# A graph attention layer: gather as three 128-column products into one set of columns, row sums from a column of ones, one residual step, loops written out

### Which function is being tuned?

```python
e_0 = leaky_relu(einsum('bid,bjd->bij', h * a_0[:, 0], h), 0.2)   # h = x
scores = where(adj == 1, e_0, -9e15)
alpha = softmax(scores, axis=-1)
x = layernorm(x + einsum('bij,bjd->bid', alpha, h), axis=-1)
```

### What was edited?

The gather makes three products for each tile instead of two: high part of the probabilities against the high part of x with a column of ones (129 columns), high part against the rest of x (128), and rest against the high part with the ones (129). All three add into the same PSUM columns, and the 129th holds the row sum. The residual is then one DVE step, x times the row sum plus the gathered row, without a division; the normalisation carries the scale (its epsilon is multiplied by the squared sum). With that the reciprocals of the row sums, the bias step, the row-sum reading of the exponentials, the copy of x into a tile of its own (place_batch), the running maxima and the squares of x go. DVE's part in scaling and splitting the first graph's x goes to POOL and ACT. The transposed x is prepared in halves of 4 tiles instead of pairs, the normalisation in groups of 4 blocks instead of 2, adjacency and mask have 6 slots instead of 4, scores and probabilities 3 instead of 2. All loops are written out. The order on DVE and ACT within a block is another.

The diff, cut to its core (most of the lines taken out are left out here; they are those of the kernel above):

```diff
+        def scale_x(pool, b):
+
+            wait_x(pool, b)
+            if b >= X_SLOTS:
+
+                pool.wait_ge(y_ready, (b - X_SLOTS + 1) * T)
+            pool.tensor_scalar(xs[:, b % X_SLOTS, :, 0:D], x_raw[:, b % X_SLOTS, :, :], X_SCALE, 1.0,
+                               ALU.mult, ALU.mult).then_inc(xs_ready, 1)
+
+        def high_x(act, b):
+
+            act.wait_ge(xs_ready, b + 1)
+            if b >= 2:
+
+                act.wait_ge(pv_ready, (b - 1) * T)
+            act.activation(x_pair[:, b % 2, :, D:2 * D], xs[:, b % X_SLOTS, :, 0:D], ACT.Copy).then_inc(x_high_ready, 1)
+
+        def rest_x(pool, b, k):
+
+            half = slice(Q * k, Q * k + Q)
+            pool.wait_ge(x_high_ready, b + 1)
+            pool.tensor_tensor(x_pair[:, b % 2, half, 0:D], xs[:, b % X_SLOTS, half, 0:D], x_pair[:, b % 2, half, D:2 * D],
+                               ALU.subtract).then_inc(x_split, 1)
+
...
+        def merge(dve, g):
 
...
+                dve.wait_ge(probs_ready, g - ROW_SLOTS + 1)
+            dve.tensor_tensor_reduce(out=neg_scores[:, g % ROW_SLOTS, :], in0=ps_edge[:, g % 2, :], in1=sloped[:, g % 2, :],
+                                     scale=-1.0 / E_SCALE, scalar=3.0e38, op0=ALU.add, op1=ALU.min,
+                                     accum_out=row_min[:, g:g + 1]).then_inc(scores_ready, 1)
+
+        def exponentials(act, g):
+
+            act.wait_ge(scores_ready, g + 1)
+            if g >= ROW_SLOTS:
+
+                act.wait_ge(pT_ready, g - ROW_SLOTS + 1)
+            act.activation(probs[:, g % ROW_SLOTS, :], neg_scores[:, g % ROW_SLOTS, :], ACT.Exp, bias=row_min[:, g:g + 1],
+                           scale=-1.0).then_inc(probs_ready, 1)
+
...
+        def gather(pe, g):
+
+            b = g // T
+            if g % T == 0:
+                pe.wait_ge(x_split, 2 * b + 2)
             pe.wait_ge(lo_ready, g + 1)
-            if not first:
+            if g >= 1:
 
                 pe.wait_ge(y_ready, g)
             for j in range(T):
                 pj = slice(j * P, (j + 1) * P)
-                pe.matmul(ps_out[:, 0:2 * D], pT_hi[:, s % 2, pj], x_batch[:, j, :, :].rearrange("p m d -> p (m d)"),
+                pe.matmul(ps_out[:, 0:D + 1], pT_hi[:, g % 2, pj], x_pair[:, b % 2, j, D:2 * D + 1],
                           start=(j == 0), stop=False)
-                last = pe.matmul(ps_out[:, 0:D], pT_lo[:, s % 2, pj], x_batch[:, j, 0, :], start=False, stop=(j == T - 1))
+                pe.matmul(ps_out[:, 0:D], pT_hi[:, g % 2, pj], x_pair[:, b % 2, j, 0:D], start=False, stop=False)
+                last = pe.matmul(ps_out[:, 0:D + 1], pT_lo[:, g % 2, pj], x_pair[:, b % 2, j, D:2 * D + 1],
+                                 start=False, stop=(j == T - 1))
             last.then_inc(pv_ready, 1)
 
...
+        def residual(dve, g):
+
+            b, t = g // T, g % T
+            if g >= 2 * Q:
+
+                dve.wait_ge(out_ready, g // Q - 1)
             dve.wait_ge(pv_ready, g + 1)
...
+            dve.scalar_tensor_tensor(y[:, g % (2 * Q), 0:D + 1], xs[:, b % X_SLOTS, t, :], ps_out[:, D:D + 1],
+                                     ps_out[:, 0:D + 1], op0=ALU.mult, op1=ALU.add).then_inc(y_ready, 1)
...
+        def normalise(pool, i):
+
+            k = i % 2
+            tiles = slice(Q * k, Q * k + Q)
+            mean_even, mean_odd = stats[:, tiles, 1], stats[:, tiles, 4]
+            squares_even, squares_odd = stats[:, tiles, 2], stats[:, tiles, 5]
...
+            pool.tensor_scalar(sum_scaled, y[:, tiles, D], 2.0 * EPS ** 0.5 * X_SCALE, 1.0,
+                               ALU.mult, ALU.mult).then_inc(ln_step, 1)
...
+            pool.tensor_tensor(sum_squared, sum_scaled, sum_scaled, ALU.mult)
...
+            pool.tensor_tensor(variance_4, variance_less, sum_squared, ALU.add).then_inc(ln_step, 1)
...
+            for h in range(2):
+                prepare_transposes(pe, h)
+            keep_warm(WARM_GAP)
...
+            edges(pe, 0)
+            edges(pe, 1)
+            edges(pe, 2)
+            transposes(pe, 0)
+            pe.wait_ge(ones_ready, 1)
+            for g in range(G):
+                b, t = g // T, g % T
+                if t in (1, 3) and b + 1 < B:
+                    prepare_transposes(pe, 2 * b + 2 + t // 2)
+                if g + 3 < G:
+                    edges(pe, g + 3)
+                if g + 1 < G:
+                    transposes(pe, g + 1)
+                gather(pe, g)
...
+            for h in range(2):
+                prepare_high(act, h)
+            high_x(act, 0)
+            slope(act, 0)
+            slope(act, 1)
+            exponentials(act, 0)
+            slope(act, 2)
+            split_high(act, 0)
+            exponentials(act, 1)
+            for g in range(G):
+                b, t = g // T, g % T
+                if g + 3 < G:
+                    slope(act, g + 3)
+                if t in (1, 3) and b + 1 < B:
+                    prepare_high(act, 2 * b + 2 + t // 2)
+                if g + 1 < G:
+                    split_high(act, g + 1)
+                if t == 2 and b + 1 < B:
+                    high_x(act, b + 1)
+                if g + 2 < G:
+                    exponentials(act, g + 2)
             with act.If(needs_general(act)):
...
+            dve.tensor_reduce(faults[:, 3 * G:3 * G + 1], a_0[:, :], axis=AX_X, op=ALU.max, apply_absolute_value=True)
+            for h in range(2):
+                prepare_rest(dve, h)
+            merge(dve, 0)
+            merge(dve, 1)
+            for g in range(G):
+                b, t = g // T, g % T
+                if g + 2 < G:
+                    merge(dve, g + 2)
+                split_rest(dve, g)
+                if g >= 1:
+                    residual(dve, g - 1)
+                if g >= 2:
+                    statistics(dve, g - 2)
+                if t in (1, 3) and b + 1 < B:
+                    prepare_rest(dve, 2 * b + 2 + t // 2)
```

More of the change, by code:

```diff
@@ L35 @@
 WARM_GAP = 9
-P_LOG_SCALE = 6.931471805599453
+ADJ_SLOTS = 6
+MASK_SLOTS = 6
+X_SLOTS = 3
+ROW_SLOTS = 3
+Q = 4
 def gnn_layer(nc, x, adj, a_all, out):
@@ L168, in gnn_layer @@
         edges_ready = sem("edges_ready")
-        warm_ready = sem("warm_ready")
-        first_loaded = [sem(f"first_loaded{k}") for k in range(2)]
-        batch_ready = sem("batch_ready")
         sloped_ready = sem("sloped_ready")
-        leaky_ready = sem("leaky_ready")
-        bias_ready = sem("bias_ready")
+        scores_ready = sem("scores_ready")
         probs_ready = sem("probs_ready")
@@ L355, in make_mask @@
[L355 to L370, removed]
@@ L372, in prepare_transposes @@
-        def prepare_transposes(pe, q, i, k, first=False):
-            if first:
-                pe.wait_ge(first_loaded[i], 16)
-            else:
[L377 to L382, removed]
-            last.then_inc(prepT_ready, 1)
[L385 to L394, removed]
-                act.wait_ge(factor_ready, 1)
-            act.activation(hT[:, 2, tiles, :], prep_place(q, first), ACT.Copy, scale=a_factor[:, 0:1]).then_inc(prep_high_ready, 1)
@@ L398, in prepare_rest, with wait_x @@
[L398 to L402, removed]
+        def wait_x(eng, b):
+            if b == 0:
+                for k in range(2):
+                    eng.wait_ge(first_loaded[k], 16)
+            else:
+                eng.wait_ge(x_loaded[b % X_SLOTS], 16 * (b // X_SLOTS + (1 if b % X_SLOTS else 0)))
@@ new lines, in load_adj, with load_x @@
+        def load_adj(sp, g):
+            if g >= ADJ_SLOTS:
+                sp.wait_ge(mask_ready, g - ADJ_SLOTS + 1)
+            s = g % ADJ_SLOTS
+            sp.dma_start(adj_in[:, s, :], adjg[g]).then_inc(adj_loaded[s], 16)
+        def load_x(sp, b):
+            if b >= X_SLOTS:
+                sp.wait_ge(xs_ready, b - X_SLOTS + 1)
+                sp.wait_ge(prepT_ready, 2 * (b - X_SLOTS) + 2)
+            s = b % X_SLOTS
+            sp.dma_start(x_raw[:, s, :, :], xd[b]).then_inc(x_loaded[s], 16)
@@ new lines, in store_out, with prep_place, prepare_transposes @@
+        def store_out(sp, i):
+            sp.wait_ge(out_ready, i + 1)
+            sp.dma_start(outq[i], y_out[:, i % 2, :, :]).then_inc(out_stored[i % 2], 16)
+        def prep_place(h):
+            if h == 1:
+                return ps_trans[:, 0:Q, :].rearrange("p t d -> p (t d)")
+            return ps_prep[:, :]
+        def prepare_transposes(pe, h):
+            b, k = h // 2, h % 2
+            if b == 0:
+                pe.wait_ge(first_loaded[k], 16)
+            else:
+                wait_x(pe, b)
+            if h >= 2:
+                pe.wait_ge(hT_ready, h)
+            for s in range(Q):
+                last = pe.transpose(prep_place(h)[:, s * P:(s + 1) * P], x_raw[:, b % X_SLOTS, Q * k + s, :], ident[:, :])
+            last.then_inc(prepT_ready, 1)
@@ new lines, in prepare_high, with prepare_rest @@
+        def prepare_high(act, h):
+            b, k = h // 2, h % 2
```

(237 more changed lines are left out.)

264 lines of the change are left out of this document (41 added, 223 removed).

### What does the profiler show before the change?

The page is one execution under the profiler, slowest core; times in us unless marked ns, Lnnn a source line. Parts: engine busy times, 40 slices in busy tenths (PEclk is TensorE's granted clock), DMA queues, the critical chain, the costliest instruction groups (busy, mean ns, idle before and its releaser), DMA issues.

```text
span 295.3 us, 8197 instructions
## 1 busy us (share of the span) xinstructions
PE 270.2 (91%) x2098; PEld 194.3 (66%) x2129; DVE 257.0 (87%) x646; ACT 241.6 (82%) x409; POOL 217.2 (74%) x549
## 2 busy tenths in 40 slices
PE   6769999999999999999999999999999999999850
PEld 3237777776777667766776677767676667777640
DVE  3969999989998999989989998988989799888962
ACT  4399989989898889888988889998898897877720
POOL 1654873888868897888788888879687999764444
PEclk9999999999999999999999999999999999999997
DMA  5954503434555444445554343455539555100010
GB/s 156 353 184 160 181 22 121 134 130 149 178 178 177 157 116 124 158 156 178 178 178 151 102 161 135 161 178 178 174 108 342 190 163 164 29 6 20 18 31 23
DMA packets 27323, 42.08 MB, mean 142 GB/s; under 512 B 2736, under 2 KB 19120, under 8 KB 27312
## 3 DMA queue, kind: packets, MB, share of 16 engines
q1 hardware_dynamic: 27312, 41.95, 44.0%
HBM read 37.75 MB, written 4.19 MB: 142 GB/s over the span
## 4 chain that ended last, share of the span: by engine, by line
PE 44%; DVE 13%; DMA 12%; issue 11%; POOL 11%; ACT 4%; SPq 2%; POOLq 1%; DVEq 1%; ACTq 0%
PE ps_edge L421 15%; DMA adj_in<-in_adj 10%; PE ps_out L495 10%; PE ps_trans L467 9%; PE ps_out L497 5%; PE ps_edge L426 5%; POOL mask L362 3%; DVE leaky L442 3%; ACT pT_hi L476 2%; DVE y_rest L520 2%; POOL ln L562 2%; DVE pT_lo L481 2%; DMA g_x<-in_x 1%; POOL y_out L574 1%; PE ps_prep L382 1%
## 5 line engine op out<-in xcount | busy, mean ns | idle before, releaser
L421 PE MATMUL ps_edge<-hT 128*128 (+1 forms) x384 | 93.5, 380 | 3.7 <-DVE row_max L442 2.3
L495 PE MATMUL ps_out<-x_batch,pT_hi 128*128 128x256 f16 x512 | 91.5, 273 | 4.7 <-DVE y L526 2.9
L362 POOL TENSOR_SCALAR mask<-adj_in 128x1024 bf16<-128x1024 int32 x64 | 68.1, 1065 | 34.5 <-DMA adj_in<-in_adj 32.8
L497 PE MATMUL ps_out<-x_batch,pT_lo 128*128 128x128 f16 x512 | 87.9, 219 | 0.0
L481 DVE TENSOR_TENSOR pT_lo<-ps_trans,pT_hi 128x1024 f16<-128x1024 f32 x64 | 78.0, 1218 | 8.0 <-ACT pT_hi L476 7.5
L457 ACT ACTIVATE probs<-leaky,exp_bias 128x1024 f32<-128x1024 f32 x64 | 74.0, 1157 | 10.6 <-DVE exp_bias L449 10.2
L442 DVE CUSTOM_DVE_ANT_0 leaky<-ps_edge,sloped 128x1024 f32<-128x1024 f32 x64 | 78.0, 1219 | 4.7 <-ACT sloped L433 2.2
L433 ACT ACTIVATE sloped<-ps_edge 128x1024 f32<-128x1024 f32 x64 | 65.8, 1028 | 19.5 <-PE ps_edge L426 19.4
L467 PE MATMUL ps_trans<-ident,probs 128*128 128x128 f32 x512 | 66.9, 274 | 4.5 <-DVE pT_lo L481 2.3
L476 ACT ACTIVATE pT_hi<-ps_trans 128x1024 f16<-128x1024 f32 x64 | 65.8, 1029 | 6.3 <-PE ps_trans L467 4.9
L467 PEld LDWEIGHTS ps_trans<-ident,probs 128*128 128x128 f32 x512 | 58.2, 140 | 14.3 <-ACT probs L457 5.1
(11 more groups left out here) (75 smaller groups left out, 264.8 us busy)
## 6 DMA issues: line engine op xcount, KB each, us to landing
adj_in<-in_adj SPq DMA_DIRECT2D x64, 512.0 KB, 4.5
out<-y_out SPq DMA_DIRECT2D x32, 128.0 KB, 4.2
x_raw<-in_x SPq DMA_DIRECT2D x28, 128.0 KB, 2.1
g_x<-in_x SPq DMA_DIRECT2D x2, 256.0 KB, 3.6
a_cols<-in_a SPq DMA_DIRECT2D x4, 0.5 KB, 5.1
a<-in_a SPq DMA_DIRECT2D x1, 0.5 KB, 2.0
```

Source lines behind the costliest of these rows:

```text
L362: pool.tensor_scalar(mask[:, s, :], adj_in[:, s, :], -1.0, NO_EDGE, ALU.add, ALU.mult).then_inc(mask_ready, 1)
L421: pe.matmul(z[:, c * BANK:(c + 1) * BANK], w, hT[:, m, bass.ds(batch + c * (BANK // P), BANK // P), :].rearrange("p t d -> p (t d)"), star ...
L495: pe.matmul(ps_out[:, 0:2 * D], pT_hi[:, s % 2, pj], x_batch[:, j, :, :].rearrange("p m d -> p (m d)"), start=(j == 0), stop=False)
L497: last = pe.matmul(ps_out[:, 0:D], pT_lo[:, s % 2, pj], x_batch[:, j, 0, :], start=False, stop=(j == T - 1))
```

### How long did it take before?

| what | value |
|---|---|
| time, median of 3 runs | 295.93 us (295.76 to 296.58) |
| profiled execution, span | 295.3 us |
| PE busy | 270.2 us (91%) |
| PEld busy | 194.3 us (66%) |
| DVE busy | 257.0 us (87%) |
| ACT busy | 241.6 us (82%) |
| POOL busy | 217.2 us (74%) |
| DMA | 42.08 MB, mean 142 GB/s |
| granted TensorE clock | full in every slice of the page but the last (9 or more tenths) |

### Did it help?

The kernel now needs 8.4% more time.

The changed kernel takes 321.4 us (median of 4 runs, 320.23 to 323.93) against 296.25 us before (median of 4): a ratio of 1.084, 95% interval 1.078 to 1.090. It is slower by 8%; 289 us were forecast.

The account below looks back on a forecast made before the run. PE was taken to bound the kernel from first gather to last. Start -2.5, loop -5 (6 less 1) and end +0.4 sum to -7.1 us, so 289 us, range 281 to 296.

Parts of the forecast that it names:

- TensorE bounds the loop and its own work hardly changes: Gathers: PE is the limit; three products take the same 0.165 us a tile, plus 1 us for extra columns over 512 tiles.
- The rival that was named: Gather: each product with its weight load needs half of 0.165 us, tile 0.25 us, about 331 us; slower overall given 0.20.
- The work taken off DVE and ACT gives back most of TensorE's gaps: Loop: less DVE and ACT work returns most of PE's gaps, 6 us less, minus 1 us for extra columns.
- The start: Before the first gather: DVE's split and scan of x go, but ACT, POOL and first edge products end last; 2.5 us less.
- The end: After the last gather: gains a residual step and pays two more normalised tiles; 0.4 us more.
- The sum: Whole kernel: start -2.5, loop -5 and end +0.4 give -7.1, so 289 us.

### Why was the prediction wrong?

The main cause: the written-out program puts the preparation of the next graph's x into a place in a step that has no room. For 14 halves of x, two for each of the seven later graphs, ACT takes the high parts (1.05 us) behind the slope of the newest scores, and DVE takes the rests (1.27 us) ahead of the merge of the same scores; the split of the transposed probabilities stands behind that merge, and TensorE, whose own work covers only 0.37 us of the 2.34 us delay, waits 1.97 us each time. That is 27.6 us, and the clock falling to 1.2 GHz behind four of the gaps cost 6.7 us more in the profiled run. The loop is only 27.8 us longer, since the change also gains some 6.5 us there. With DVE's part moved one block later, an edit of two lines, the kernel took 296.65 instead of 321.4 us; with ACT's part alone moved ahead of the slope it took 291.71 us in one run, and with both moves 289.43 us (the kernel before took 297.58 us beside these runs).

Point by point:

- **TensorE bounds the loop and its own work hardly changes: right.** A gather tile takes 0.17 us in the changed kernel and 0.165 before; over 64 blocks that is some 3 us, where 1 us was added. The rival that was named, three weight loads making a tile 0.25 us and the kernel 331 us, came near the measured time but is not what happened: with the three products and the one residual step alone put into the kernel before it took 292.46 us (291.06 to 295.11), 0.981 of its time. The Trainium skill, TensorE: Matmul & The Clock Gate, section Back-to-back issue gap, gives about 81 ns for a matmul of 128 columns in a stream of weight loads and matmuls; as an estimate by that page, 24 products a block would take 1.94 us and 64 blocks 37 us more than at the spacing measured. The traces here show 56 to 57 ns between starts, with a weight load for each, and the measurement decides.
- **The work taken off DVE and ACT gives back most of TensorE's gaps, 5 us in the loop: this step failed.** It counted what leaves the two engines (DVE's busy time did fall by 53 us) and took for granted that what stays is placed no worse. The loop took 27.8 us more. The two kernels differ in the order: before, ACT took the high parts ahead of the slope, DVE took the rests behind the merge and in pieces of two tiles, and the split of a block stood ahead of the merge. The forecast gave the new order no price. With the rests moved one block later and the high parts ahead of the slope the loop was 6.7 us shorter than before, against the 5 forecast, and TensorE was busy for 39.89 of 40 us: the gain is there, but not in the order that the change has. About 4 us of it came with the three products and the one residual step alone, put into the kernel before (260.3 us from the first block's transposes to the last's, where the kernel before took 264.3); what gives the rest was not taken apart. Putting only the split back ahead of the merge was not tried either.
- **The start, 2.5 us less: right.** The first gather came 2.9 us earlier.
- **The end, 0.4 us more: too small.** It is 1.9 us longer. The last normalisation holds four blocks instead of two: its power step took 1.02 us instead of 0.70, and its last scaling steps 1.31 us on the chain instead of 0.45.
- **The sum.** 289 us were forecast, and 289.43 us were measured once the rests and the high parts had been moved. That this is so near is partly luck. As an estimate from the gathers' lengths, the loop's 6.7 us are some 10 us of gaps less 3 us of longer gathers, where 6 less 1 were forecast; the end lost 1.5 us more than forecast; and the kernel before took 297.58 us beside that run, so the gain was 8.2 us and not 7.1.

An in-order engine does what the step shows: DVE stood idle for 1.1 us with the sloped scores ready (101.72 to 102.81 us), since the rests were first in its program. The Trainium skill, TensorE: Matmul & The Clock Gate, section Architectural detail (on the array), says that ScalarE's and VectorE's queues are strictly first in, first out; the trace agrees, with those 1.1 us.

### What carries over to other kernels?

When a change rewrites the order of programs, price the order as well as the work: for each step take the chain from what PE produces last to what it waits for next (here slope, merge, split: 3.4 us in a plain step, from 121.31 to 124.73) and see which occasional pieces now stand inside it and how much slack that chain has. A piece that comes twice in eight blocks doesn't show in mean busy times (DVE 63%, ACT 67% here), yet it stopped the bounding engine every time. Put such pieces where their engine idles anyway: ahead of the instruction that waits for PE, or behind the one that PE waits for.

### What did the runs show of the hardware?

A product of 128 or 129 columns that adds into the same PSUM columns as the one before it, with a weight load of its own, starts 56 to 57 ns after it, three or 24 in a row; two products of 256 and 128 columns took 165 ns. So splitting a wide product into two narrow ones, with the same weights loaded twice, cost 0.02 us of a block's gather at the same number of columns: 1.34 us in the kernel before with three products (150.82 to the next edge product at 152.16) against 1.32 with two. With 129 columns in two of the three products it took 1.37 us.

The granted clock fell to half behind 4 of 14 idle stretches of TensorE, all of 1.97 us as recorded, and not behind the other 10; with one or both orders mended, where the waits for the split transposes that come with the halves of x are at most 0.48 us, it stayed at full to the last gather, also behind two waits of 1.38 and 1.10 us in the last blocks. What sets the four apart was not tried.
